# Moving one weight load behind the stacking of example 0, and reordering row-group copies and two adapter products

**Profile.** How to read it: one execution, slowest core, us unless ns; L and a number is a source line. 1 busy time by engine, 2 the same in 40 slices (tenths; PEclk the granted TensorE clock), 3 DMA queues, 4 the chain that set the end, 5 groups by cost and what they waited for, 6 DMA issues and landing times.

```text
span 337.4 us, 6716 instructions
## 1 busy us (share of the span) xinstructions
PE 306.7 (91%) x2644; PEld 237.2 (70%) x2644; DVE 209.4 (62%) x418; ACT 207.2 (61%) x416; POOL 106.1 (31%) x98
## 2 busy tenths in 40 slices
PE   0599788997989998999999999999999999999996
PEld 0133226876778758769769868878977977967895
DVE  0022225875798776886786786787686787721843
ACT  0223114556466783669759768777777886786561
POOL 4000054654253370570440431332233233143220
PEclk9999999999999999999999999999999999999999
DMA  7999999959899317926337426516615601001010
GB/s 243 427 421 420 421 390 407 414 155 145 361 154 325 134 31 118 291 56 98 43 94 110 49 78 100 77 66 99 91 58 102 94 25 42 2 20 47 1 33 31
DMA packets 18623, 52.89 MB, mean 157 GB/s; under 512 B 2960, under 2 KB 5648, under 8 KB 15136
## 3 DMA queue, kind: packets, MB, share of 16 engines
q1 hardware_dynamic: 18592, 52.47, 54.8%
HBM read 41.82 MB, written 10.50 MB: 155 GB/s over the span
## 4 chain that ended last, share of the span: by engine, by line
PE 68%; DMA 13%; DVE 6%; ACT 6%; SPq 2%; issue 2%; POOL 1%; ACTq 0%; DVEq 0%; POOLq 0%
PE PS L953 33%; PE PS L1153 9%; PE PS L1135 7%; DMA qk_scr<-qk_parts 6%; PE PS L1111 5%; DMA ring<-wdelta_in 5%; PE PS L1255 5%; DMA base<-base_in 2%; ACT h2T_hi L489 2%; PE PS L1163 2%; PE PS L984 2%; SPq L262 2%; PE PS L991 1%; DVE negmax L777 1%; ACT probs L646 1%
## 5 line engine op out<-in xcount | busy, mean ns | idle before, releaser
L777 DVE TENSOR_REDUCE negmax<-PS 128x2 f32<-128x512 f32 x128 | 82.4, 686 | 17.5 <-PE PS L1111 14.8
L646 ACT ACTIVATE probs<-PS 128x512 f32<-128x512 f32 x128 | 69.5, 598 | 29.4 <-PE PS L1135 28.6
L367 POOL TENSOR_TENSOR rs<-ve,neghalf 128x2 f32<-128x2 f32 x16 | 13.4, 840 | 90.2 <-DVE ve L712 89.6
L953 PE MATMUL PS<-wf_hi,g_hi 128*128 128x256 f32 x128 | 38.8, 303 | 0.0
L953 PE MATMUL PS<-h2T_hi,wf_hi 128*128 128x256 f32 x124 | 38.2, 308 | 0.0
L1255 PE MATMUL PS<-ring,hbd 128*32 128x512 f32 x128 | 25.5, 763 | 11.9 <-DMA base<-base_in 11.1
L953 PE MATMUL PS<-wf_lo,g_hi 128*128 128x256 f32 x128 | 36.2, 283 | 0.0
L953 PE MATMUL PS<-wf_hi,g_lo 128*128 128x256 f32 x128 | 36.1, 282 | 0.0
L953 PE MATMUL PS<-h2T_lo,wf_hi 128*128 128x256 f32 x124 | 34.9, 282 | 0.0
L953 PE MATMUL PS<-h2T_hi,wf_lo 128*128 128x256 f32 x124 | 34.9, 281 | 0.0
L1153 PE MATMUL PS<-probs,v_all 128*32 128x256 f32 x512 | 34.3, 385 | 0.2 <-ACT probs L646 0.2
(11 more groups left out here) (139 smaller groups left out, 667.2 us busy)
## 6 DMA issues: line engine op xcount, KB each, us to landing
ring<-wdelta_in SPq DMA_DIRECT2D x15, 1024.0 KB, 16.2
qk_scr<-qk_parts SPq DMA_DIRECT2D x7, 1024.0 KB, 6.8
q_stack<-qk_scr SPq DMA_DIRECT2D x48, 128.0 KB, 4.7
k_stack<-qk_scr SPq DMA_DIRECT2D x48, 128.0 KB, 5.2
wf_f<-wf_in SPq DMA_DIRECT2D x2, 1024.0 KB, 14.8
a<-a_scr SPq DMA_DIRECT2D x8, 256.0 KB, 3.2
out<-X SPq DMA_DIRECT2D x7, 256.0 KB, 2.6
ring<-wdelta_in SPq DMA_DIRECT2D x2, 512.0 KB, 16.9
```

What stands on the lines that cost most here:

```text
L367: pool.tensor_tensor(rs[:, :], ve[:, :], neghalf[:, :], ALU.pow).then_inc(rs_ready, 1)
L646: act.activation(probs[s % 2][:, j].rearrange("p t q -> p (t q)"), bank(S_BANKS[n % 3]), ACT.Exp, scale=DH ** -0.5).then_inc(exp_done, 1)
L777: dve.tensor_reduce(negmax[:, :, r * NE * G + e * G + g], bank2(banks[n % len(banks)]), AX.X, ALU.max, negate=True).then_inc(sm_read, 1)
L953: m = pe.matmul(out_, lhs[a], rhs[c], start=first and i == 0 and a == c == 0, stop=last and i == n - 1 and a == 1, **kw)
```

**Starting point.**

| | before |
|---|---|
| median of 3 runs | 339.69 us |
| profiled execution, its own time | 339.25 us |
| its span in the trace | 337.4 us |
| TensorE matmul (PE) busy | 306.7 us, 91% |
| VectorE (DVE) busy | 209.4 us, 62% |
| ScalarE (ACT) busy | 207.2 us, 61% |
| GpSimd (POOL) busy | 106.1 us, 31% |
| moved by DMA | 52.89 MB, mean 157 GB/s |
| chain that ended last | PE 68%, DMA 13%, DVE 6%, ACT 6% |

**Computes.**

```python
# adapter: x [8,256,256], h = cond_256 [8,64]
dWd = ((h @ Wdd.T + bdd) * 0.1).reshape(B, 128, 256);  dWu = ((h @ Wdu.T + bdu) * 0.1).reshape(B, 256, 128)
x = x + relu(x @ (Wd + dWd)^T + bd) @ (Wu + dWu)^T + bu          # per example: down, then up
# block
t = silu(h @ W_t1.T + b_t1) @ W_t2.T + b_t2
g1, b1, g2, b2, a1, a2 = split(silu(t + fside) @ W_c.T + b_c, 6)
q, k, v = split((layernorm(x) * g1 + b1) @ W_qkv.T + b_qkv, 3)    # 16 heads of 16
o = softmax(q k^T / 4) v
x = x + (o @ W_o.T + b_o) * a1
x = x + (gelu((layernorm(x) * g2 + b2) @ W_f1.T + b_f1) @ W_f2.T + b_f2) * a2
```

**Patch.** The load of `wf1_f` is issued behind the stacking of example 0, where it was ahead of `save(0)`, and the explicit wait for all 16 chunks in front of it is gone. The stacking copies go by row group first and by part second, for every example. On TensorE, `down(1)` and `up(1)` stand later: the modulation columns come ahead of `down(1)`, and `up(1)` comes behind `down(2)`.

```diff
             def stack(b, w, dst):
-                for n, part in enumerate(STACK_PARTS[w]):
-                    for r in range(RT):
+                for r in range(RT):
+                    for n, part in enumerate(STACK_PARTS[w]):
                         row = r * ROWS + n * DH
                         sp.dma_start(dst[b % 2][row:row + DH].rearrange("d e g n -> d e (g n)").bitcast(FP32),
                                      qk_scr[b, :, r, :, w, part].rearrange("e d n -> d e n")).then_inc(stacked[b % 2], 16)
...
             sp.dma_start(wo_f[:, :], wo_in).then_inc(ld_wo, 16)
-            sp.wait_ge(delta_done, NCHUNK)
-            sp.dma_start(wf1_f[:, :], wf1_in).then_inc(ld_wf1, 16)
 
             save(0)
             sp.wait_ge(ones_set, 2)
             sp.wait_ge(qk_saved[0], 16)
             stack(0, 0, q_stack)
             stack(0, 1, k_stack)
+            sp.dma_start(wf1_f[:, :], wf1_in).then_inc(ld_wf1, 16)
             sp.wait_ge(down_done, 4)
             sp.dma_start(wf2_f[:, :], wf2_in).then_inc(ld_wf2, 16)
             save(1)
...
             down(0)
             pe.wait_ge(delta_ready, NCHUNK // 2 + 1)
             up(0)
-            down(1)
             pe.wait_ge(act_cond, 2)
             pe.wait_ge(ld_wc1, 16)
             columns(4, range(4), wc, s2).then_inc(pe_cond, 1)
-            up(1)
+            down(1)
             h1_transpose(0)
             down(2)
+            up(1)
             project_q_first()
```

**Estimate beforehand.** The prediction took a loop between TensorE, its helpers and a full DMA queue to bound the kernel around the change. It added 0.6 us of passed-on delay to 339.7 us: 340.3 us, range 337.0 to 342.4.

**Outcome.** Run time went up by 0.89%.

The changed kernel takes 342.98 us (median of 8 runs, 341.39 to 343.76) against 339.47 us (338.72 to 341.7) for the kernel before: ratio 1.0089, 95% interval 1.0061 to 1.0117. The medians lie 3.5 us apart; the ratio makes it 3.0 us. The profiled execution took 343.82 us, with a span of 342.0 us (before: 339.25 and 337.4 us).

What follows compares the result with a forecast made beforehand.

Steps and rivals of the forecast that it cites:

- The save of example 0 lands about 2.5 us sooner: DMA queue: without the 1 MB weight load ahead, save(0) lands at about 68.4 instead of 70.9 us; TensorE's 2.23 us wait goes.
- That gain is given back at the second save: DMA queue: same bytes precede save(1), landing near 90.7 us as before; example 3's query parts wait for it.
- ScalarE waits for the weight, and the ReLU ends at 87 to 88 us: ScalarE: weight wanted at 81.15 us lands at 85.0 to 85.9; ReLU ends late instead of 83.2; up(5) slips 1.3 to 2.2.
- From the slip to the end, 0.2 to 1.0 us: After up(5): VectorE's 1.13 us of slack absorbs part; 0.2 to 1.0 us remains and passes through nearly always busy TensorE.
- The predicted 0.6 us: End of kernel: the delay passed on from the up(5) slip, added to 339.7 us.
- The TensorE reorder is worth nothing by itself: TensorE start: no gain, as the next normalisation waits for GpSimd's reciprocal root, not the modulation columns.
- The order of the stacking, left without a price: DMA stacking copies: the effect of their new order was given no size in the forecast time.
- The path to a faster kernel that went through quicker stacking: Stacking 2 to 3 us faster removes waits of 2.23 and 1.13 us: about 336.5 us; faster by over 1%: 0.12.

**Why the prediction was right about the stall and wrong about what follows it.**

The prediction was 340.3 us with a range of 337.0 to 342.4 us, a little slower than before; measured were 342.98 against 339.47 us, slower by 3.5 us (3.0 us by the ratio, 1.0089). The main cause is that the feed-forward weight, now loaded behind the stacking of example 0 (the twelve copies that lay its q and k parts under each other), comes too late for ScalarE, which has the rounding of it in the middle of its in-order stream. TensorE therefore stands idle for 3.8 us before the second adapter product of example 5, `up(5)`, and its granted clock falls from 1.00 to 0.50 for the next 5 us. With the load moved and nothing else, the kernel took 342.65 us against 340.09 us of the kernel before; with all of the change but the load, 340.23 us.

Point by point:

- The save of example 0 lands about 2.5 us sooner: nearly right. It landed 2.3 us sooner with the load alone moved (68.6 instead of 70.9 us), and 1.9 us sooner in the changed kernel, where the reorder issues it 1.1 us later. TensorE's wait of 2.23 us before its first early maximum (row maxima of example 0 that it computes ahead) went.
- That gain is given back at the second save, which should land at 90.7 us and hold the query parts of example 3: this did not happen in the changed kernel. There the save landed at 92.1 us, and the query parts started at 94.42 us, behind TensorE's products. The gate is real, but it stands behind the first loss. With the load moved and the rounding put later, ScalarE no longer stood still for the weight, yet TensorE stood 3.50 us behind that save, which landed at 91.0 us, and the kernel took 341.28 us (ratio 1.0032, 1.001 to 1.0053). With the save moved ahead of the other weight load besides, it took 337.91 us, 2 us less than the kernel before.
- ScalarE waits for the weight, and the ReLU ends at 87 to 88 us: nearly right. The weight landed at 86.1 us with the load alone moved and at 87.15 us in the changed kernel (85.0 to 85.9 predicted), and the ReLU ended at 87.6 and 88.7 us. `up(5)` slipped by 1.9 us with the load alone (1.3 to 2.2 predicted), and by 2.9 us with the reorder too.
- From the slip to the end, 0.2 to 1.0 us: this is the step that failed. It carried only the delay, at full clock, and put the price of a slower TensorE at nothing. The idle stretch brought the clock down to 1.2 GHz, and the work from `up(5)` up to the third early maximum took 7.1 us (87.70 to 94.80, the load alone moved), where it had taken 4.8 us (85.84 to 90.61). With 28 matmuls without use in the gap, and every wait left as it was, the clock stayed at 1.00, that stretch took 4.6 us and the kernel 340.37 us. So of the 2.6 us that the moved load costs, about 2.1 us are the clock, by the ratios, and 0.5 us the delay itself (95% interval 0 to 1.0 us). The predicted 0.6 us is in keeping with that for a kernel whose clock does not fall.
- The TensorE reorder is worth nothing by itself: the time bears it out within the noise, the reason given for it does not. The kernel with the reorder and without the moved load took 340.23 us (1.0011, 0.999 to 1.0031), so up to 1 us is possible. The reason was that the path there goes through GpSimd. In the changed kernel the clock fell near 57 us, `up(1)` ran at the low clock, and the chain that ended last goes through it and the query products from 59.9 us on; the transposes of example 1 came 1.3 us later than before.
- The order of the stacking, left without a price: no effect. With the load moved and the old TensorE order, the kernel took 342.65 us with the old order of stacking and 342.68 us with the new one, and the throughput stays at about 134 GB/s. The path to a faster kernel that went through quicker stacking did not come about; the two waits that it took away make 3.4 us, which gives 336.3 and not 336.5 us.

What stays open is the share of the reorder in the changed kernel: 342.98 us with it and 342.68 us without it are within each other's spread, though the transposes of example 1 and `up(5)` came 1.2 us later with it. The changed kernel with its own gap filled was not run.

**What to carry to other kernels.**

When a load is moved down a queue, look for the earliest instruction that waits for it, and at everything that stands behind that one in its engine's stream: here one rounding, whose result is first read at 119.6 us in the kernel before, held up at 82 us a ReLU that TensorE needed at once. Price a new TensorE wait of 2 to 4 us not by its length alone but with the slower work behind it: here a wait of 3.6 us cost about 0.5 us as a delay and 2.1 us as a lost clock, by the runs with the gap empty and filled. And before a transfer is brought forward, follow the chain to the next transfer in the same queue: moving the load paid only once the rounding had been put later and the next save ahead of the other load (337.91 us against 339.92 us). That save ahead of the other load by itself was not tried, so how much of these 2 us needs the moved load is not known.

**What the runs showed of the hardware.**

- The fall of the clock did not go by the length of the last wait. In the profiled executions it stayed at 1.00 after idle stretches of 2.23 us (before) and 0.96 us (rounding late, save first), and fell after 0.97 us (near 57 us in the changed kernel), 1.76 us (without the moved load), 3.50, 3.61 and 3.82 us. At the level of 0.50 an `up` of four matmuls took 1.9 to 2.1 us instead of 1.03 us.
- The same kernel keeps its clock in one execution and loses some in another. The mean granted clock of the kernel before was 0.985 to 1.00 in 41 executions; that of the changed kernel was 0.985 to 0.99 in all 15, and that of the kernel with the gap filled 0.994 to 1.00 in 12.
- A fall of the clock can be cheap. Without the moved load it was low from about 85.6 to 89 us, before a later wait, and the time was 1.0011 of that of before (0.999 to 1.0031). Among the executions of the kernel before, the 14 at 0.99 or less took on average 0.8 us longer than those at 0.994 or more in one session, and 0.2 us in the other.
- Copies of 128 KB into 16 rows each, several in flight, moved about 134 GB/s, with the DMA engines shown as busy all the time, in either order of the row groups, against some 420 GB/s for loads into 128 rows.
- Transfers of 1 MB that stood in one queue landed in the order of issue, about 2.5 us apart (first weight, save, second weight at 86.1, 88.6 and 91.0 us in the fastest kernel). The Trainium skill, "DMA: Bandwidth & Descriptors", section "Queues, rings and completion order", says that each engine consumes its descriptors in ring order, while completion need not follow; in these traces the landings did: the save of example 1 came 2.5 us sooner once 1 MB less stood ahead of it (88.6 instead of 91.0 us).
